# Transposing the softmax weights on VectorE in every attention group, with the modulation on ScalarE and an earlier start for GpSimd

## What was changed

Four things. `BY_BLOCKS` goes from 8 to 0, so that groups 0 to 14 all take the form that groups 8 to 14 had: VectorE transposes `probs`, and `g_pair` stands ahead of the output (group 15 still has TensorE transpose). ScalarE modulates all four feature blocks of the next group, except for group 1, where VectorE keeps two; in exchange ScalarE's sums of squares, and a modulation of the first MLP pair, move behind the exponentials. GpSimd's chunk of weights waits for the transposes of its group and no longer for the key terms of the next. In the prologue the load of the first group's transposed input moves behind the first block of the value and projection weights.

```diff
-BY_BLOCKS = 8
+BY_BLOCKS = 0
...
+        def film_act(m):
+
+            return 2 * m + 2 if m < 2 else KD * m
...
-            load_xT(0)
             for k in range(KD):
                 sp.dma_start(wvT_sb[:, k, :], wvT[tokens(k), :]).then_inc(vp_loaded[k], 16)
                 sp.dma_start(wp_sb[:, k, :], wp[tokens(k), :]).then_inc(vp_loaded[k], 16)
+                if k == 0:
+                    load_xT(0)
...
-                    pool.wait_ge(key_done, (KD + 1) * (n + 2))
+                    pool.wait_ge(pT_done, n + 1)
                     sum_weights(n)
...
             def h_high(m, k):
-                if k < 2:
+                if m < 2 and k < 2:
                     act.wait_ge(h_done_dve, 2 * m + k + 1)
                 else:
-                    act.wait_ge(h_done_act, 2 * m + k - 1)
+                    act.wait_ge(h_done_act, film_act(m) + k - KD + 1)
...
+                if n == 11:
+                    sums_high(0, sq_attn, sq_halves_attn)
                 if n < LAST:
                     wait_used(act, scored, n)
-                    modulate(n + 1, 2)
-                    modulate(n + 1, 3)
+                    for k in range(2 if n == 0 else 0, KD):
+                        modulate(n + 1, k)
...
-                if n in (13, 14):
-                    modulate_pair(0, 2 * (n - 13))
-                if 0 < n <= LAST - 3 and n != 9:
-                    sum_squares(n + 3)
...
+                if 0 < n <= LAST - 3:
                     sum_squares(n + 3)
+                if n in (13, 14):
+                    modulate_pair(0, 2 * (n - 13))
...
                     keep_g(n + 1, 0)
                     if n == 9:
                         squares_of_pair(0, sq_attn, (0, 1))
-                    if n < BY_BLOCKS:
-                        key_high(n + 1)
                     keep_g(n + 1, 1)
-                    if n >= BY_BLOCKS:
-                        key_high(n + 1)
+                    key_high(n + 1)
...
-                    if n == 10:
-                        sums_high(0, sq_attn, sq_halves_attn)
...
-                dve.wait_ge(h_done_act, 2 * n + 2)
-                dve.wait_ge(h_done_dve, 2 * n + 2)
+                dve.wait_ge(h_done_act, film_act(n))
+                if n < 2:
+                    dve.wait_ge(h_done_dve, 2 * n + 2)
...
                     scale_x(n + 1)
-                    modulate(n + 1, 0)
-                    modulate(n + 1, 1)
+                if n == 0:
+                    modulate(1, 0)
+                    modulate(1, 1)
```

## The program it belongs to

```python
def rmsnorm(x, w):
    return x * jax.lax.rsqrt(jnp.mean(x * x, axis=-1, keepdims=True) + EPS) * w

def film(x, cond, w, b):
    ss = cond @ w + b
    scale, shift = jnp.split(ss, 2, axis=-1)
    return x * (1.0 + scale[:, None, :]) + shift[:, None, :]
x_in = x
h = film(rmsnorm(x, norm1_w), cond, film1_w, film1_b)
Q = h @ q_w + q_b
K = h @ k_w + k_b
V = h @ v_w + v_b
scores = jnp.einsum('bnd,bmd->bnm', Q, K) * D ** (-0.5)
attn = jax.nn.softmax(scores, axis=-1)
out = jnp.einsum('bnm,bmd->bnd', attn, V)
x = x_in + (out @ proj_w + proj_b)
x_in = x
h = film(rmsnorm(x, norm2_w), cond, film2_w, film2_b)
h = jax.nn.gelu(h @ mlp_w1 + mlp_b1, approximate=False) @ mlp_w2 + mlp_b2
return x_in + h
```

## The kernel as it stood

| | before |
|---|---|
| time, median of 3 runs | 1738.24 us (1738.21 to 1740.19) |
| the profiled execution's own time | 1739.1 us |
| its span | 1737.3 us |
| TensorE (PE) busy | 1731.8 us (100%) |
| VectorE (DVE) busy | 1324.5 us (76%) |
| ScalarE (ACT) busy | 891.3 us (51%) |
| GpSimd (POOL) busy | 198.7 us (11%), all in the attention groups but for small norms |
| granted TensorE clock | 1.000 over the span |
| the chain that ended last | PE 98% of the span |
| VectorE's `scale_x`, four blocks of 128x512, group 7 (GpSimd busy beside it) | 5.40 us |
| the same in group 11 (GpSimd idle) | 2.50 us |
| ScalarE's film of two blocks (eight of 128x128) | 3.18 us |
| ScalarE's sum of squares of a group (four of 128x512) | 2.47 us |
| GpSimd's idle time ahead of a chunk of weights, up to the release by the key terms | 7.36 us |

### Profiler output for the unedited kernel

The page is one execution under the profiler, slowest core; times in us unless marked ns, Lnnn a source line. Parts: engine busy times, 40 slices in busy tenths (PEclk is TensorE's granted clock), DMA queues, the critical chain, the costliest instruction groups (busy, mean ns, idle before and its releaser), DMA issues.

```text
span 1737.3 us, 23169 instructions
## 1 busy us (share of the span) xinstructions
PE 1731.8 (100%) x8208; PEld 1454.4 (84%) x8208; DVE 1324.5 (76%) x1891; ACT 891.3 (51%) x1497; POOL 198.7 (11%) x204
## 2 busy tenths in 40 slices
PE   9999999999999999999999999999999999999999
PEld 8888888888888888888888888888888888888887
DVE  6888788888876886697688769768866975885477
ACT  6645454664644654554465455446544554653344
POOL 1568685000000000000000000000000000000000
PEclk9999999999999999999999999999999999999999
DMA  9487777733257678777767877876787777677666
GB/s 358 137 287 277 271 293 277 255 129 89 58 174 203 193 266 266 204 241 263 232 189 267 268 206 236 267 233 193 266 264 205 236 259 241 189 243 246 193 228 204
DMA packets 201858, 395.56 MB, mean 228 GB/s; under 512 B 23888, under 2 KB 27984, under 8 KB 199696
## 3 DMA queue, kind: packets, MB, share of 16 engines
q1 hardware_dynamic: 201488, 393.55, 70.0%
q0 software_dynamic: 112, 0.26, 0.0%
q10 hardware_dynamic: 144, 0.26, 0.0%
HBM read 330.99 MB, written 62.98 MB: 227 GB/s over the span
## 4 chain that ended last, share of the span: by engine, by line
PE 98%; DMA 1%; SPq 0%; issue 0%; DVE 0%; ACT 0%; DVEq 0%
PE psum L750 35%; PE psum L770 23%; PE psum L606 14%; PE psum L778 12%; PE psum L720 3%; PE psum L655 3%; PE psum L656 3%; PE psum L660 3%; DMA wp_sb<-wp_dram 1%; PE psum L671 1%; PE psum L670 1%; PE psum L675 1%; PE psum L629 1%; PE psum L707 0%; PE psum L795 0%; SPq L410 0%
## 5 line engine op out<-in xcount | busy, mean ns | idle before, releaser
L750 PE MATMUL psum<-op_hi_P,ring 128*128 128x512 f32 x1792 | 551.9, 389 | 0.0
L770 PE MATMUL psum<-stage_hi,ring 128*128 128x512 f32 x1784 | 440.6, 389 | 0.0
L750 PEld LDWEIGHTS psum<-op_hi_P,ring 128*128 128x128 f32 x1792 | 336.2, 188 | 69.6
L770 PEld LDWEIGHTS psum<-stage_hi,ring 128*128 128x128 f32 x1784 | 334.8, 188 | 69.5
L1002 ACT CAST stage_hi<-x 128x1024 fp32r<-128x1024 f32 x224 | 235.4, 1054 | 235.2 <-PE psum L770 223.1
L750 PE MATMUL psum<-op_lo_P,ring 128*128 128x512 f32 x896 | 348.6, 389 | 0.0
L1470 DVE TENSOR_TENSOR stage_lo<-x,stage_hi 128x1024 fp32r<-128x1024 f32 x224 | 273.3, 1223 | 72.4 <-ACT stage_hi L1002 72.2
L986 ACT ACTIVATE x<-x,vecs 128x512 f32<-128x512 f32 x192 | 138.1, 723 | 278.3 <-DVE x L1457 278.2
L778 PE MATMUL psum<-stage_lo,ring 128*128 128x512 f32 x892 | 238.4, 389 | 0.0
L750 PEld LDWEIGHTS psum<-op_lo_P,ring 128*128 128x128 f32 x896 | 168.2, 188 | 35.0
L778 PEld LDWEIGHTS psum<-stage_lo,ring 128*128 128x128 f32 x892 | 167.4, 188 | 34.8
(11 more groups left out here) (194 smaller groups left out, 2306.1 us busy)
## 6 DMA issues: line engine op xcount, KB each, us to landing
ring<-wu_scratch SPq DMA_DIRECT2D x448, 256.0 KB, 3.0
ring<-wd_scratch SPq DMA_DIRECT2D x448, 256.0 KB, 2.9
x_tok<-x_dram SPq DMA_DIRECT2D x16, 1024.0 KB, 11.7
xT_in<-xT_dram SPq DMA_DIRECT2D x16, 1024.0 KB, 8.9
x2T_scratch<-xT_in SPq DMA_DIRECT2D x32, 512.0 KB, 4.6
hn<-x2T_scratch SPq DMA_DIRECT2D x32, 512.0 KB, 5.2
xres<-x2T_scratch SPq DMA_DIRECT2D x32, 512.0 KB, 4.9
out_dram<-xres SPq DMA_DIRECT2D x31, 512.0 KB, 4.3
```

Source lines behind the costliest of these rows:

```text
L750: mm = pe.matmul(to, wt, b, start=q in FRESH and t == 0, stop=t == len(steps) - 1, skip_group_check=True)
L770: mm = pe.matmul(bank(q, dt), a[:, dt, part, :], stage_hi[r][:, e, :], start=q in FRESH and ss == 0 and e == 0 and part == 0, stop=False, ...
```

## On the chip

Slower: a run takes 0.62% more time than it did.

The changed kernel took 1749.98 us (1749.87 to 1750.24), beside 1739.49 us for the kernel before: slower, by a ratio of 1.0062 with a 95% interval from 1.0051 to 1.0072. The profiled execution's span grew from 1737.3 to 1748.4 us, by 11.1 us.

The account below looks back on a forecast made before the run. TensorE was taken to bound the kernel from end to end; 3.9 us from its transposes plus 1.0 us from the prologue made 4.9 us, 1738.2 to about 1733.4 us. It predicted 1733.5 us, between 1732.0 and 1738.0.

Parts of the forecast that it names:

- TensorE sheds its transposes: Groups 0 to 7: TensorE no longer transposes, 29.65 us a group becoming 29.16 us, 3.9 us less for eight.
- The load order of the prologue: Prologue: first value and projection weights land ahead of 1 MB of input; about 1.0 of 1.2 us wait returns.
- What is added lies on engines with slack: Other engines: transposes in group 11 ended 1.95 us before the output needing them; some 1.2 us slack should stay.
- The rival that was named: GpSimd stretches VectorE's transposes to about 10 us, TensorE waits some 4 us in eight groups, about 1765 us; slower 0.12.
- the tightest: Group 9, with the second film's splitting on ScalarE, has least room and may cost a microsecond.

## Review

### Why the prediction was wrong, and the change slower

The prediction was 1733.5 us, faster by about 4.9 us (1738.2 - 4.9 is 1733.3 us, where its sum names 1733.4); the measured time was 1749.98 us, slower by 0.6%. Point by point:

**TensorE sheds its transposes, 0.49 us in each of eight groups: right.** Once GpSimd was released one step earlier, ahead of the transposes, no output waited, and each of groups 1 to 8 took 29.16 us; in the kernel before those with TensorE's transposes took 29.65 us.

**The load order of the prologue returns about 1.0 us: right.** The wait of 1.2 us for the first value and projection weights is gone from the profile, and the first scores started at 49.33 us in place of 50.14 us, 0.8 us earlier. In the profiles of all five kernels with the new order they started 0.8 to 1.3 us earlier.

**What is added lies on engines with slack, of which some 1.2 us should stay before the output: this step failed.** One part of it came true: GpSimd was idle for about 6.5 us around the transposes, and they ran undisturbed. But the slack was read in group 11, where GpSimd has no weights left, and carried over to the groups in which it has. There none was left: the transposes came 1.5 to 1.8 us late, and a group took 30.92 us. The prediction asked only what GpSimd would do to the transposes. They were never stretched: 5.05 us in every one of these kernels, GpSimd beside them or not. What was stretched is the rest of VectorE's work. GpSimd, started at the end of the transposes, ran beside the key terms, which had been free of it before: 7.6 us, where they took 3.6 us. It was still running at the low halves: 5.1 us for 2.5 us. With the film on ScalarE between them these two close a loop from one set of transposes to the next of 30.9 us, and TensorE, which needs only 29.16 us, waits for the transposes in groups 1 to 8. In the two kernels with another release no more than one of the two stayed at its full length in any group. Released by the key terms, as before the change, GpSimd left these at 3.6 us and the low halves at 4.4 to 5.5 us, and one output waited; released ahead of the transposes, it left the key terms at 5.9 to 7.5 us and the low halves at 2.5 to 3.6 us, and none waited.

**The main cause, with its number.** From the output of group 0 to that of group 8 the changed kernel took 314.46 - 66.51 = 247.95 us; with GpSimd released by the scaled probabilities, ahead of the transposes and not behind them, and nothing else changed, it took 299.81 - 66.53 = 233.28 us. These 14.7 us are all but 0.1 us of the difference between the two: the span fell from 1748.4 to 1733.6 us, and the time to 1735.14 us, 0.24% faster than the kernel before and 1.6 us over the forecast. The recorded waits for the transposes sum to 12.4 us of it; the rest, some 0.3 us a group, lies right around the waits. With GpSimd's operations cut to one column from the second chunk on, the waits went too (1737.01 us, one wait left beside the whole chunk).

The Trainium skill, "SBUF — State Buffer", section "Who interferes with whom", says that a VectorE instruction with two SBUF inputs contends with a GpSimd instruction that reads SBUF, and that one with at most one SBUF input, outside the two-port modes, does not. The traces agree: an operation of the key terms with two SBUF inputs took 0.75 us alone and 1.65 us beside GpSimd (means over the window from 150 to 270 us, with GpSimd's work narrow and in the changed kernel), while a transpose, with one input, took 0.303 us on average both ahead of GpSimd's chunk, in the changed kernel, and beside it, with GpSimd released one step earlier.

**The rival that was named had the right engine and the wrong victim.** It had GpSimd stretch the transposes to 10 us, for 1765 us. The transposes stayed at 5.05 us; the loss per group was 1.8 us, not 4, by way of the key terms and the low halves.

**Was it the film on ScalarE instead?** No. With the whole film on ScalarE and GpSimd released ahead of the transposes no output waited. With VectorE's half of the film put back the kernel took 1761.86 us: the film operations on VectorE were stretched as well, to 6.78 us, and a group took 32.56 us. The move does cost something in one place that the prediction did not name: in group 11 ScalarE's copy of the norm's sums stands behind the longer film and behind the sums of squares that were moved, and TensorE waits 0.6 us for it. From the output of group 10 to that of group 11 it took 30.56 us, against 29.61 us before, so about 1 us. With VectorE's half of the film put back, and the squares left behind the exponentials, it took 419.56 - 389.92 = 29.64 us; with the whole film on ScalarE and the squares back in their place it was not measured. Group 9, which the prediction called the tightest, was no slower than before by more than 0.2 us (32.91 for 32.79 us).

**The sum, with these terms:** 3.9 and 0.8 us less from TensorE's transposes and the prologue, 1.0 us more in group 11, 14.7 us more in groups 1 to 8: 11.0 us more, against 11.1 us in the spans.

**Why the old release is not the answer either.** With the release by the key terms put back the groups took 29.16 us again, with one wait of 0.8 us, but the kernel took 1740.57 us, the same as before within the measurement. GpSimd then ended so late that the load of the second film's weights, which stands behind the store of its last chunk, held TensorE up in group 9: that group took 338.19 - 300.52 = 37.67 us, 4.9 us more than before. The wait was 3.1 us of it, and a stretch at the lower granted clock behind it, 1.2 GHz in place of 2.4, about 1.5 us (eight matmul steps in 3.35 us, 0.23 us each at the full clock). So the later release spared the loop and lost what the change had won in a second chain that GpSimd's end sets.

### What to carry to other kernels

When GpSimd and VectorE share a stage, the place of GpSimd's release is a choice of which VectorE operations it runs beside. List VectorE's operations of the period with their lengths alone and beside GpSimd, and start GpSimd where the ones that are not stretched begin: here one step, the 5.05 us of the transposes, made 14.7 us in eight groups. Then look for what waits on GpSimd's end, as the load of the second film's weights did here. And read slack in a stage in which the same engines are at work: here the slack of a group with GpSimd idle did not carry over to those in which it worked.

### What the runs showed of the hardware

VectorE's transposes of 32x128 were untouched by GpSimd: in the kernel that releases GpSimd as they start, all 240 took 299 to 311 ns, most of those of groups 0 to 7 beside GpSimd's chunks and the later ones without them. The interference cuts both ways: a subtraction of GpSimd took 1.29 us beside the transposes and 1.62 us beside the low halves, and GpSimd's whole busy time grew from 198.7 to 217.8 us when its chunks lay beside the key terms and the low halves. One tensor input was not enough to be spared: VectorE's film, with one tensor and per-partition factors, took 2.13 us for eight operations alone and 6.78 us beside GpSimd, the largest stretch that was seen here.
